# Reordering four queues around a handover: an activation ahead of a copy, a subtraction ahead of a normalization, a mask behind the heads

## The diff under test

Three lists of calls are reordered; no instruction is added, dropped or altered. ScalarE runs tile 0's fourth first-layer activation before the copy of tile 1's turned `x`. GpSimd runs tile 1's four mask operations as soon as tile 1's heads are divided (`catt_done` 2), in front of the two reciprocal deviations instead of behind them. VectorE computes the lower part of block 2 between the moments and the normalization of tile 1.

```diff
# ScalarE
             gelu(0, 0, 1)
             copy_heads(1)
             gelu(0, 0, 2)
+            gelu(0, 0, 3)
             copy_x(0, 1)
-            gelu(0, 0, 3)
             copy_q(1)
             cross_exp(1, 0)
# GpSimd
             pool.wait_ge(x2_cut, 1)
             for part in range(2):
                 lower_hidden_weights(1, part)
+
+            pool.wait_ge(catt_done, 2)
+            for b in range(B):
+                turn_mask(1, b)
             reciprocal_deviation(0, 1, 0)
             reciprocal_deviation(0, 1, 1)
-            for b in range(B):
-                turn_mask(1, b)
             second_residual(1)
# VectorE
             moments(0, 1, 0)
             moments(0, 1, 1)
+            cut_hidden(0, 2)
             normed(0, 1, 0)
             normed(0, 1, 1)
-            cut_hidden(0, 2)
             cut_hidden(0, 3)
             mask_scores(1, 0)
```

## What the kernel has to compute

```python
# self-attention: H = 16 heads, dk = 8; rel_k, rel_v are indexed by clip(j - i, -32, 32) + 32
scores = (einsum('bihd,bjhd->bhij', Q, K) + einsum('bihd,ijd->bhij', Q, rel_k)) / sqrt(dk)
attn = softmax(scores)
ctx = einsum('bhij,bjhd->bihd', attn, V) + einsum('bhij,ijd->bihd', attn, rel_v)
x = layernorm(x + ctx.reshape(B, S, D) @ Wo.T + b_o)
# cross-attention: one head of 128
s = where(mask == 0, -1e9, (x @ Wq.T + bq) @ (c @ Wk.T + bk).T / sqrt(128))
x = layernorm(x + (softmax(s) @ (c @ Wv.T + bv)) @ Wo.T + bo)
# network: 128 -> 512 -> 512 -> 512 -> 128
h = silu(x @ w1.T * s1) * (x @ w2.T * s2)
h = gelu(h @ h1.T * t1)
h = gelu(h @ h2.T * t2)
x = layernorm(x + h @ w3.T * s3)
```

## Baseline

| | before |
|---|---|
| median of 3 runs | 234.88 us |
| lowest, highest | 233.95, 235.4 us |
| profiled execution, its own time | 235.14 us |
| span of the profile | 233.3 us |
| mean granted TensorE clock | 0.951 |
| TensorE matmul busy | 196.7 us (84%) |
| VectorE busy | 157.9 us (68%) |
| ScalarE busy | 126.3 us (54%) |
| GpSimd busy | 91.6 us (39%) |

### One profiled run, no edit

How to read it: one execution, slowest core, us unless ns; L and a number is a source line. 1 busy time by engine, 2 the same in 40 slices (tenths; PEclk the granted TensorE clock), 3 DMA queues, 4 the chain that set the end, 5 groups by cost and what they waited for, 6 DMA issues and landing times.

```text
span 233.3 us, 4751 instructions
## 1 busy us (share of the span) xinstructions
PE 196.7 (84%) x1874; PEld 142.6 (61%) x1874; DVE 157.9 (68%) x351; ACT 126.3 (54%) x198; POOL 91.6 (39%) x153
## 2 busy tenths in 40 slices
PE   8981989987879897899687888999829999999991
PEld 4641656654637565667554574778616878787890
DVE  5791999999598997627987757597640463683014
ACT  4820487765444447765756794785233755664220
POOL 5208133225557356644996525610491030030003
PEclk9996799999976999999999999999986999999997
DMA  5399568861000000105130032200000000000001
GB/s 165 93 240 226 166 186 216 213 226 33 2 1 3 3 0 5 31 6 176 34 155 3 0 112 75 90 0 3 0 0 0 0 1 3 0 14 33 3 0 45
DMA packets 13774, 14.93 MB, mean 64 GB/s; under 512 B 1592, under 2 KB 11064, under 8 KB 13368
## 3 DMA queue, kind: packets, MB, share of 16 engines
q1 hardware_dynamic: 12696, 13.71, 20.2%
q10 hardware_dynamic: 1056, 0.92, 1.8%
HBM read 12.33 MB, written 2.29 MB: 63 GB/s over the span
## 4 chain that ended last, share of the span: by engine, by line
PE 45%; DVE 29%; DMA 7%; POOL 6%; ACT 6%; issue 4%; ACTq 1%; SPq 1%; POOLq 0%; DVEq 0%
PE ps L734 18%; DVE mq L1318 14%; PE ps L637 5%; PE ps L719 4%; DVE mr L1321 4%; DMA k_st<-k_way 3%; DVE R L1348 3%; PE ps L595 3%; PE ps L575 2%; PE ps L554 2%; PE ps L679 2%; POOL flat L1157 2%; PE ps L758 2%; PE ps L701 2%; POOL silu L1193 1%
## 5 line engine op out<-in xcount | busy, mean ns | idle before, releaser
L734 PE MATMUL ps<-hid,h_upper 128*128 128x512 f32 x128 | 42.4, 413 | 6.2 <-DVE hid L1475 5.4
L1318 DVE TENSOR_REDUCE mq<-ps 128x2 f32<-128x512 f32 x64 | 41.0, 681 | 7.5 <-PE ps L554 7.5
L554 PE MATMUL ps<-k_st,q_st 128*128 128x256 bf16 x128 | 25.1, 295 | 10.6 <-DMA k_st<-k_way 5.8
L734 PEld LDWEIGHTS ps<-hid,h_upper 128*128 128x128 f32 x128 | 23.8, 193 | 13.3 <-DVE hid L1475 6.6
L1172 POOL TENSOR_SCALAR rstd<-mv 128x2 f32<-128x2 f32 x12 | 2.7, 223 | 62.5 <-DVE mv L1418 62.3
L933 ACT ACTIVATE poth<-ps 128x512 f32<-128x512 f32 x32 | 19.0, 594 | 12.1 <-DVE ps L1345 12.0
L734 PE MATMUL ps<-hid,h_lower 128*128 128x512 f32 x64 | 25.5, 398 | 0.0
L1157 POOL COPY flat<-q_st 128x512 bf16<-128x512 bf16 x32 | 21.9, 692 | 4.8 <-PE ps L498 4.2
L918 ACT ACTIVATE R<-ps 128x1024 f32<-128x1024 f32 x16 | 16.0, 1026 | 13.5 <-PE ps L531 13.5
L575 PE MATMUL ps<-flat,k_st 128*128 128x128 bf16 x256 | 20.5, 225 | 3.1 <-ACT poth L933 2.2
L554 PEld LDWEIGHTS ps<-k_st,q_st 128*128 128x128 bf16 x128 | 11.0, 120 | 19.6 <-DVE mq L1318 11.7
(11 more groups left out here) (153 smaller groups left out, 401.5 us busy)
## 6 DMA issues: line engine op xcount, KB each, us to landing
k_st<-k_way SPq DMA_DIRECT2D x21, 128.0 KB, 3.4
h_whole<-in_h SPq DMA_DIRECT2D x2, 1024.0 KB, 5.9
q_st<-q_way SPq DMA_DIRECT2D x9, 128.0 KB, 3.4
q_way<-q_part SPq DMA_DIRECT2D x4, 192.0 KB, 4.0
k_way<-k_part SPq DMA_DIRECT2D x4, 192.0 KB, 4.0
slide<-in_relv SPq DMA_DIRECT2D x1, 768.0 KB, 8.3
xT_sb<-in_xT SPq DMA_DIRECT2D x2, 256.0 KB, 3.0
ctx_sb<-in_ctxT SPq DMA_DIRECT2D x1, 512.0 KB, 4.6
```

What stands on the lines that cost most here:

```text
L554: last = mm(ps[:, n % 2, e * S:(e + 1) * S], positions(f, b, h), k_st[:, b, h, :], start=True, stop=True)
L734: last = mm(ps[:, BANKS[f][o], :], h_part[layer][m][:, c:c + P], hid[f][:, layer, a, k, :], start=(k == 0 and n == 0), stop=(k == NO - 1 a ...
L1318: v.tensor_reduce(mq[:, at, h:h + 2], ps[:, n % 2, :].rearrange("p (h j) -> p h j", h=2), AX.X, ALU.max).then_inc(nat_read, 1)
```

## Forecast, written ahead of the run

Around 170 us TensorE was taken to be bound by a handover, not its own work. Handover 5.1 and clock 2.3 sum to 7.4 us, less part of a possible 1.1 and 0.1 to 0.2 for waits: 227.9 us, range 226.5 to 230.2.

## Measured

Run time went down by 2.9%.

| | before | after |
|---|---|---|
| median | 234.97 us (4 runs) | 228.17 us (4 runs) |
| lowest, highest | 233.95, 235.4 us | 227.63, 228.44 us |
| ratio of the times, 95% interval | | 0.9714 [0.9677, 0.9751] |
| span of the profile | 233.3 us | 226.6 us |
| mean granted TensorE clock | 0.951 | 0.968 |

What follows compares the result with a forecast made beforehand.

Steps and rivals of the forecast that it cites:

- a meeting of VectorE with GpSimd: Block 3's lower part and GpSimd's residual may meet again at 169.2, taking back up to 1.1 us, of which a part counted.
- small waits: New small waits in the reordered kernel, counted as taking back 0.1 to 0.2 us.
- the clock's term: Behind the idle before block 3, granted clock 0.64 for 6.40 us should stay at full level, giving back 2.3 us.
- The handover: TensorE's wait for block 3's lower part: block 3 starts at about 169.9 in place of 174.97, 5.1 us less.
- The masks: Tile 1's masks on GpSimd (4.56 us) would run from 161.1 to 165.7, ahead of the deviations at 166.2.
- All behind moves with it: Everything behind the 7.4 us sum is TensorE's chain and moves with it.
- The other side: Masks beside VectorE's subtractions stretch to twice 4.56 us or more, hold deviations until 171; idle and low clock stay, 235.5 us.

## Review

### Why the prediction was right, with one term too large

The main cause of the 6.8 us is that tile 0's fourth activation no longer waits in ScalarE's queue for the copy of tile 1's `x`, which it has nothing to do with. Moved alone, it brought the kernel from 234.6 to 228.9 us (ratio 0.9748 [0.9706, 0.979]), and 5.52 of the 6.84 us that the profile shows between tile 1's last moments (the mean and variance for its normalization) and the end of its cross scores. Which share it has on top of the other two moves was not run.

The forecast was 227.9 us in a range of 226.5 to 230.2; measured were 228.17. The main steps held, but that the total came within 0.3 us is partly luck. The terms summed to 7.4 us, of which about 0.4 was held back for a meeting of VectorE with GpSimd and for small waits. That meeting cost the critical path nothing, and what was held back for it covered the clock's term, which was 0.5 us too large. Step by step:

- **The handover, forecast at 5.1 us.** The prediction had the activation start when its matmuls end, near 166.8, with its lower part at 169.2 and TensorE's block 3 (the matmuls that need that lower part) at 169.9 in place of 174.97. Measured: 166.99, 169.31 and 170.05. Counted from the last moments, block 3 starts 5.03 us sooner.
- **The clock, forecast at 2.3 us: this term was mis-sized, it measured 1.8.** The prediction took the share of the clock that was not granted, 0.36, times the 6.40 us behind the idle. That is to say that all that ran low, block 3, the projection of the queries and the next block, 4.64 us, would take half as long, 2.32 us. That TensorE's idle caused the low clock was right: with the idle filled by four useless matmuls and nothing shortened, the granted clock of the stretch rose from 0.64 to 1.00, and the work from block 3 to the end of the cross scores took 4.59 us in place of 6.41. But not all of it halved, and the faster work met a new wait. Block 3, directly behind a wait, took 1.65 us at the low clock and 0.96 at the full one, not 0.83. Then ScalarE's copy of the queries, 0.76 us with its handovers, came onto the path in place of the block of 1.28 us that used to cover it and of which half is 0.64. With the projection's 0.87 us these make the 2.60 us that it took until the cross scores started. And the scores started fresh behind that copy: they took 2.0 us, where before, directly behind running work and already at full clock, they took 1.77. So 0.3 us are lost ahead of the scores and 0.2 in them, and that is the difference. The 0.64 is a mean over a stretch that began at the lower of the two levels, 1.2 GHz, and ended at 2.4 GHz; the kernel after has 2.4 GHz throughout. The Trainium skill (TensorE: Matmul & The Clock Gate, the part on the clock gate) says that the gate follows how busy TensorE has lately been; the filled idle agrees.
- **The masks, forecast to run from 161.1 to 165.7 and to end ahead of the deviations (GpSimd's part of the normalization).** They ran from 161.25 to 166.17, stretched from 4.56 to 4.92 us, and the deviations started at 166.28. Alone, their move was worth 0.90 us: the residual then no longer met the late lower part (0.69 in place of 1.76 us), but the low clock reached 0.3 us further into the cross scores. On top of the other two it was worth 0.2 us in the profile: without it the kernel took 227.73 us (ratio 0.9695 [0.9633, 0.9757]), which the times don't tell from 228.17.
- **The meeting of VectorE's lower part with GpSimd's residual addition, feared for up to 1.1 us.** They did meet, at 169.3 to 169.5, but VectorE was first by 0.17 us, which the prediction had left open: its lower part took 0.68 us, and GpSimd's residual bore the wait (1.67 in place of 1.26 us), off the critical path. The meeting that did cost was another: block 2's lower part at 167.22 now runs beside a deviation of GpSimd at 167.40, which took 0.57 in place of 0.22 us, and the second pair of the normalization starts 1.74 us behind the moments, not 1.47. The prediction had it "as before"; 0.18 us of that came back, as the pair itself ran in 0.60 in place of 0.78 us.
- **All behind moves with it.** From the end of the cross scores to the end of the span it took 51.92 us before and 51.95 us after.
- **The other side, forecast at 235.5 us** (masks stretched to twice their time hold up the deviations): they were stretched by 0.36 us. With the masks' move alone the kernel took 233.29 us, ratio 0.9947 [0.9913, 0.998].

VectorE's move alone gave 231.48 us (ratio 0.9875 [0.9839, 0.9911]): it starts the transpose sooner, and with it the copy that the activation still waited for. That is why the single gains in the profile, 5.52, 2.76 and 0.90 us for the moves on ScalarE, VectorE and GpSimd, don't add up: all three shorten one wait.

### What to carry to other kernels

Where an engine idles long for one operand, follow that operand back through each queue, and ask in each whether the instruction stood ready behind another one that it doesn't need; here one swapped pair of calls, alone, was worth 5.5 of 6.8 us. Price TensorE's idle with the slow stretch behind it, but take that price from the same matmuls at both clocks in the trace and not from the clock's share of a window. Changes that shorten the same wait are to be measured alone and together, and read between two fixed points of the chain where the part ahead of them varies.

### What the runs showed of the hardware

- **Whoever comes first keeps the other out.** A VectorE subtraction with both inputs in SBUF and a GpSimd addition of the same kind don't share, they follow each other. Before, GpSimd started at 173.11 and VectorE at 173.16: 1.26 us for GpSimd, 1.76 for VectorE. After, VectorE started at 169.31 and GpSimd at 169.48: 0.68 us and 1.67. In each case the later one lasted until about the end of the first plus its own time. The Trainium skill (SBUF — State Buffer, on the two separate sides) states an exclusive lock that the first takes for its whole instruction; these two pairs agree.
- **A mask operation did not keep such a subtraction out, but waited for one.** Before, VectorE's subtraction started at 169.12, inside a GpSimd mask operation (168.47 to 169.56, integer input), and took 0.68 us, as if alone. Here the measurement differs from the rule just cited, which would have it wait until 169.56; why it did not was not tried. The other way round it did wait: in the kernel after, the first mask operation started at 161.25, inside a subtraction of VectorE (161.08, 0.69 us), and took 1.46 us in place of 1.07 to 1.09, the whole of the masks' stretch; the next subtraction started inside it, at 161.84, and took 0.73 us.
- **The clock came back at different points.** Behind an idle of 2.65 us (VectorE's move alone) the block that follows the queries' projection was nearly at full speed again (0.80 us); behind the 3.72 us of the kernel before, the same block still ran low (1.28 us). The length of the idle alone does not settle it: behind the same 2.65 us with the masks' move alone that block took 1.28 us too, and the scores behind it 2.08. There TensorE had also stood idle for 1.54 us ahead of block 2, a wait that VectorE's move had taken away; whether that made the difference was not tried. Behind the idle of 1.5 to 1.7 us ahead of block 2, in the kernel before and in three of the variants, the work ran at full speed.
- **The part of the kernel that no variant touches differed by up to 2 us between profiles.** In the stretch of 60 to 100 us the granted clock was 0.91 before and 0.96 in the two variants whose last moments came soonest; that the one brought the other is not shown.
